# Six products without use on TensorE in each odd step of an attention loop

## The edit

After the value products of each odd step from the second pair of tiles on, TensorE makes six products of 256 columns in bf16: the identity against the keys, into columns 256 to 511 of the bank that the value products of that step go to. Nobody reads them and they signal nothing. There are 112 such steps, and so 672 products.

```diff
         WIDEN_LAG, PV_LAG, OUT_LAG = 5, 8, 10
+        WARM = 6
         A_PEELED, B_PEELED, O_BANK = 0, 4, 6
...
                         last = pe.matmul(bank(O_BANK + v.slot())[:, cols], pT[:, v.k % NV, n, :],
                                          keep["v_int"][:, n, cols], start=(n == 0), stop=(n == KB - 1))
                     last.then_inc(pv_mm, 1)
+                    if at.exists() and not at.first() and not at.even():
+                        for n in range(WARM):
+                            pe.matmul(bank(O_BANK + v.slot())[:, D:2 * D], keep["identb"][:, :],
+                                      keep["kT"][:, n, 0:D], start=True, stop=True)
                 if at.first() and at.k == BODY - 1:
```

## The program it belongs to

```python
q, k, v = ...                             # (1, 16, 2048, 16) each
q = _fq_sym(q, axis=-1)
k = _fq_sym(k, axis=-1)
v = _fq_sym(v, axis=2)
attn = jnp.einsum('bhqd,bhkd->bhqk', q, k)
attn = jax.nn.softmax(attn.astype(jnp.float32), axis=-1)
attn = _fq_unsigned(attn, axis=-1)        # 0..255 steps of the row's maximum
out = jnp.einsum('bhqk,bhkd->bhqd', attn, v)
```

## Baseline

| | us |
|---|---|
| median of 3 runs | 1011.33 (1006.74 to 1013.18) |
| the profiled execution | 1014.55, span 1012.8 |
| TensorE, matmuls | busy 748.4 (74%) |
| VectorE | busy 864.9 (85%) |
| ScalarE | busy 722.5 (71%) |
| GpSimd | busy 651.3 (64%) |

### Its profile

One profiled execution on the slowest core, in us unless ns is written; L12 is line 12 of the kernel. 1 busy time (PEld: TensorE's weight loads), 2 busy tenths in 40 slices (PEclk: granted clock), 3 DMA queues, 4 the chain that ended last, 5 costly groups with the idle time before them and its releaser, 6 DMA issues.

```text
span 1012.8 us, 22038 instructions
## 1 busy us (share of the span) xinstructions
PE 748.4 (74%) x7485; PEld 488.1 (48%) x7573; DVE 864.9 (85%) x1412; ACT 722.5 (71%) x780; POOL 651.3 (64%) x637
## 2 busy tenths in 40 slices
PE   6888898887665766676666767667767767768898
PEld 5667777776422333333333333333333333335797
DVE  2768888889898898899999999999999999996433
ACT  3365555553667857898899898999898998996220
POOL 3322233333145768789899898899898988898200
PEclk9799999998777777778788787888798887786799
DMA  8111444421434759776566566566565565656401
GB/s 275 48 27 38 89 84 88 87 53 33 84 63 73 135 90 202 144 122 120 104 125 118 108 121 119 106 125 122 107 124 112 112 119 112 116 111 127 55 41 42
DMA packets 358535, 103.37 MB, mean 102 GB/s; under 512 B 345670, under 2 KB 356188, under 8 KB 358492
## 3 DMA queue, kind: packets, MB, share of 16 engines
q1 hardware_dynamic: 358288, 102.81, 50.9%
q10 hardware_dynamic: 204, 0.02, 0.0%
HBM read 13.39 MB, written 3.15 MB: 16 GB/s over the span
## 4 chain that ended last, share of the span: by engine, by line
issue 30%; DVE 18%; PE 16%; DMA 3%; ACT 2%; DVEq 1%; SPq 1%; POOL 1%; POOLq 0%; ACTq 0%
PE ps L1687 10%; DVE s_score L1961 7%; DVE s_score L1969 5%; DVE s_score L1981 3%; DMA v1T<-s_prob 3%; PE ps L1344 2%; PE ps L1303 1%; ACT s_prob L2060 1%; PE ps L1354 1%; SPq L1642 1%; PE ps L1797 1%; PE ps L1328 1%; DVE qT L1430 0%; DVE qT L1444 0%; DMA late<-late 0%
## 5 line engine op out<-in xcount | busy, mean ns | idle before, releaser
L2060 ACT ACTIVATE s_prob<-s_score,s_bias,sq_tile 128x2048 uint8<-128x2048 f32 x256 | 535.9, 2093 | 88.8 <-POOL s_bias L2107 76.2
L2116 POOL TENSOR_SCALAR s_pT<-v1T 128x2048 bf16<-128x2048 uint8 x256 | 486.8, 1902 | 39.9 <-issue 8.9
L1687 PE MATMUL ps<-kT,v1T 128*128 128x512 bf16 x943 | 344.8, 479 | 197.4 <-DVE s_score L1981 124.7
L1981 DVE TENSOR_SCALAR_CACHE_REDUCE s_score<-ps 128x2048 f32<-128x2048 f32 x112 | 256.3, 2289 | 14.5 <-PE ps L1687 12.4
L1687 PEld LDWEIGHTS ps<-kT,v1T 128*128 128x128 bf16 x1024 | 80.7, 107 | 313.0 <-DVE s_score L1981 125.6
L1797 PEld LDWEIGHTS ps<-x_all,s_pT 128*128 128x128 bf16 x4096 | 151.8, 101 | 99.8 <-issue 59.0
L1969 DVE TENSOR_SCALAR_CACHE_REDUCE s_score<-ps,s_smax 128x1024 f32<-128x1024 f32 x144 | 184.1, 1279 | 3.0 <-PE ps L1687 2.6
L1961 DVE TENSOR_SCALAR_CACHE_REDUCE s_score<-ps 128x1024 f32<-128x1024 f32 x144 | 175.8, 1221 | 8.6 <-ACT s_prob L2060 5.2
L1797 PE MATMUL ps<-x_all,s_pT 128*128 128x16 bf16 x4096 | 147.1, 172 | 5.2 <-POOL s_pT L2116 5.1
L2107 POOL TENSOR_SCALAR s_bias<-s_smax,sq_tile 128x1 f32<-128x1 f32 x256 | 68.5, 268 | 64.1 <-issue 27.7
L1181 POOL TENSOR_SCALAR f_k<-f_k 128x512 bf16<-128x512 f32 x8 | 5.0, 621 | 78.0 <-DVE f_k L1058 78.0
(11 more groups left out here) (206 smaller groups left out, 946.1 us busy)
## 6 DMA issues: line engine op xcount, KB each, us to landing
v1T<-qT SPq DMA_DIRECT2D x32, 128.0 KB, 2.8
v1T<-s_prob SPq DMA_TRANSPOSE x256, 3.1
ctx<-in_ctx SPq DMA_DIRECT2D x8, 256.0 KB, 3.3
qT<-in_L_ffn_w SPq DMA_DIRECT2D x2, 1024.0 KB, 6.9
late<-in_L_ffn_gate_up_proj SPq DMA_DIRECT2D x4, 512.0 KB, 5.3
out<-qT SPq DMA_DIRECT2D x4, 512.0 KB, 2.6
x_all<-in_x SPq DMA_DIRECT2D x1, 1792.0 KB, 12.0
x_kept<-x_all SPq DMA_DIRECT2D x4, 256.0 KB, 2.5
```

The source lines that it names most:

```text
L1687: last = pe.matmul(bank(home + n - blocks[0]), q_tile[:, at.slot(), at.head() // 2, at.head() % 2, :], keep["kT"][:, at.head() // 2, 512 * ...
L1981: dve.tensor_scalar(score[:, n, :], four(whole_home(at)), 1.0, None, ALU.mult, ALU.max, accum_out=smax[:, n, 1:2]).then_inc(max_b, 1)
L2060: act.activation(prob[:, at.k % NP, :], score[:, n, :], ACT.Exp, bias=bias[:, n:n + 1], scale=sq_tile[:, at.slot(), 0, at.head():at.head() ...
L2116: pool.tensor_scalar(pT[:, v.k % NV, :, :].rearrange("p (w j) q -> p w j q", j=2), words[:, v.k % NW, :].bitcast(U8).rearrange("p (w q j) ...
```

## Expected

The prediction took VectorE to bound the stretch, disturbed by TensorE's falling clock. From 1011.3 us it took off 12 us of waiting and added back 4 us for remaining clock falls, giving 1003 us, range 994 to 1017 us.

## On the chip

The kernel now needs 1.5% less time.

The changed kernel takes 995.3 us (median of 4 runs, 993.7 to 997.6) against 1012.3 us before (1006.7 to 1013.9). The ratio is 0.985 (95% interval 0.981 to 0.988): 1.5% faster, at least 1.2%.

The account below looks back on a forecast made before the run.

Parts of the forecast that it names:

- VectorE bounds the stretch, and the clock is what disturbs it: Attention loop: VectorE's passes set the time; it idles 14.5 us before the long pass; granted clock averages 0.82, falls to 0.50.
- The six fit into TensorE's gap of 1.22 us at full clock: Odd step before the long pass: 1,536 added columns take at most 0.8 us, gap shrinks to about 0.5 us, path unchanged.
- About 12 us of waiting come back: Ahead of VectorE's long pass: with rarer clock falls, about 12 of the 14.5 us, mostly waits for score products, are regained.
- Take off 4 us, since the clock may still fall where VectorE writes out a tile: Once in eight pairs VectorE also writes out a tile, lengthening the gap; clock may still fall there, some 4 us lost.
- three outcomes: Whole kernel: faster by over 1% at 0.40, within 1% at 0.45, slower by over 1% at 0.15.
- The clock goes on falling as often, and the six then cost TensorE time where it has no gap: 1050 us: Loop: a third of 112 pairs at clock 0.50, each over 1 us more; about 1050 us; slower by over 1%: 0.15.

## Looking back

### Why the prediction was right, and where it was wrong

The main cause is TensorE's granted clock. Before, it fell from 2.4 to 1.2 GHz again and again in the attention loop (a mean of 0.82 of full speed), the score products then took about twice as long, and VectorE, which bounds the loop, stood still for 14.5 us ahead of its long pass: in 37 waits, every one of which ended inside a stretch of low clock or within 0.15 us of its end. With the six products the clock is 1.00 in the loop from 410 us on, and that wait is 0.5 us. That the columns do it was shown by taking them away alone: six products of 16 columns instead of 256 brought the time back to 1009.9 us, a ratio of 1.000 to the kernel before, with a clock of 0.84 and 10.5 us of waiting. With the products in every second tile only, the clock was 0.99 to 1.00 in the tiles that had them and 0.81 to 0.88 in those that had not, in one and the same execution, and the time was 1000.8 us.

Point by point:

- "VectorE bounds the stretch, and the clock is what disturbs it": right. From the first to the last long pass the loop went from 540.4 to 524.1 us with every pass of VectorE as long as before.
- "The six fit into TensorE's gap of 1.22 us at full clock": right. They take 0.82 us, where 0.8 us had been worked out, 0.24 to 0.55 us of the gap are left, and VectorE does not wait for them.
- "About 12 us of waiting come back": right in kind, a little small. The wait fell by 14.0 us. Nothing had been set down for a second part: without waits the passes follow each other more closely, and VectorE's busy time over the stretch fell by 2.3 us, from 519.2 to 516.9.
- "Take off 4 us, since the clock may still fall where VectorE writes out a tile": this is the term that missed. No row had given its size, and it was 0 us. The windows from 410 to 440 us and from 440 to 900 us, with thirteen such places in them, both have a clock of 1.00. The only falls left in the loop lay before 409 us, where VectorE also waited for ScalarE for up to 2.9 us at a time while the DMA queues loaded weights of the feed-forward part.
- Together the forecast gain was 8 us and the loop of the profiled execution became 16.3 us shorter: 4 us more for the falls that did not come, 2 us for the wait read too small, 2 us for the closer passes. That the medians differ by about as much, 17 us, does not confirm this sum: the profiled execution before was 2.3 us slower than its median, and the one after gained 5 us ahead of the loop, for which no cause is known. With three of the products the loop was as short (523.1 us against 524.1 us with six), yet the medians differed by only 12 us. From these two figures I estimate that the clock in the loop is worth some 12 to 16 us.
- The measured time of 995.3 us lay inside the forecast range, 994 to 1017 us, but 1.3 us above its lower end and 8 us below the forecast of 1003 us. The mechanism was right and its size was about half. The likeliest of the three outcomes was put at "within 1%" (0.45, against 0.40 for faster by over 1%), and it was faster by 1.5%.
- "The clock goes on falling as often, and the six then cost TensorE time where it has no gap: 1050 us": did not come, and was not near. Three products already hold the clock at 1.00 (998.5 us, ratio 0.988), so six have room to spare. The price of 1.05 us in each slow pair that this way was worked out with stood in no row, and no run shows it. The share of a third that it took for the low clock was right for the kernel before: 199 of 540 us.

The Trainium skill, page "TensorE: Matmul & The Clock Gate", section "A second HAM failure mode: psum-queue depth-cycling", says that TensorE's short idle times between groups of products, as PSUM banks are handed round, can make the clock swing between its two levels. The trace before agrees: gaps of 0.70 to 1.62 us at the hand-over of score banks, and a granted clock that is 0.50 in some windows and 1.00 in others.

### What to carry to other kernels

If TensorE isn't the bound but its products gate the engine that is, look at the granted clock in the windows of the loop and not only at its mean. Useless products can be worth their time when they fit into a gap in which TensorE waits anyway, write where nobody reads, and signal nothing; the test is to keep the instructions and take the columns away. Use no more than hold the clock, and watch the loop's code: with twelve instead of six the count of instruction loads on the page went from 24 to 79 and the kernel became 23 us slower, more than the clock had brought.

### What the runs showed of the hardware that was not expected

The granted clock did not rise in proportion to the work put into the gap. In the window from 440 to 880 us it was 0.83 without extra products, 0.84 with six products of 16 columns in each pair of units, 0.87 with one of 256 columns, and 1.00 both with three and with six of 256 columns.

The loop's code has a length from which it no longer stays loaded. With six products TensorE's loop ran without a stop for instructions (24 packets on the instruction queue, one more than before); with twelve in each of 16 odd steps, 192 instructions more (a product and its weight load each), there were 79 packets. At each of the six turns of the loop TensorE stood still, for 2.3 to 3.3 us with 256 columns and 3.4 to 5.5 us with 16. VectorE waited 20.9 and 22.9 us for it ahead of its first-half pass, against 3.4 us with six products of 256 columns. How many instructions still stay loaded lies between these two kernels and was not narrowed down. The Trainium skill, page "Runtime: NRT & Kernel Launch", section "Instruction fetch mechanics", says that instructions are loaded in blocks of 16 KiB and that a taken branch to a block that isn't loaded has to wait for it. The trace agrees: the 55 packets more moved 0.90 MB, some 16.4 KB each, and the stops lie one pass of the body apart.

The kernel before also spreads more. Its thirty executions beside the other kernels took 1002.2 to 1017.9 us, while those of the changed kernel took 993.7 to 997.6 us. The granted clock of these thirty executions of the kernel before goes with their time: the four with the highest mean clock (0.866 to 0.868 over the whole kernel) took 1002.2 to 1006.5 us, the four with the lowest (0.844 to 0.849) 1011.4 to 1017.9 us. In the changed kernel the same clock was 0.948 to 0.950. So much of the spread before is how often the clock fell; why it falls more often in one execution than in another stays open.
